# Cross-attention with a top-k search: the beginning projects batch 0 alone and threads batches 1 to 3 into the first groups of the loop

### What does this kernel compute?

```python
# B=4 batches, 256 queries, 1601 keys, 16 heads of 8, top-k = 800 of 1601
Q = (layernorm(x) @ Wq.T + bq), K = (ctx @ Wk.T + bk), V = (ctx @ Wv.T + bv)   # split into heads
scores = Q @ K^T / sqrt(8)
keep the 800 highest scores of each row, softmax over them, times V
x = x + attn @ Wo.T + bo
x = x + FFN(layernorm(x))      # 8 experts, argmax router, exact gelu, layernorm
```

### Which lines change?

Batch 0 is projected alone; its parts are stored and loaded again at once, and the first scores wait for it alone. Batches 1 to 3 are projected by instructions placed between the evictions and sign counts of groups 0 and 1. Their query parts and the last of their key parts are made by GpSimd, between its steps for group 0. The two sets of buffers for this take other places in SBUF. The fp32 copy of the keys (`kf`) is gone: VectorE forms the residual from PSUM. The keys carry a bias of minus their projected mean, so that no mean of a row has to be subtracted from its scores; the two small matmuls and the copy for that mean are gone. The values of four chunks are evicted by one instruction in place of four. `SHIFT`, the deviations of a row by which its centred scores are lifted, is 0.5 in place of 1.0. The loop from iteration 3 on and the experts' layer are as they were.

```diff
-SHIFT = 1.0
+SHIFT = 0.5
...
+        kres = [arena[:, G * NK:G * NK + NK]] + [cT[b % 2] for b in range(1, B)]
...
+            query_rows(0)
+            key_rows(0)
+            sp.wait_ge(s_pout[0], stored(0))
+            sp.wait_ge(s_cset, 1)
+            stacked(0)
+            stacked(1)
+            inputs(2)
...
+                if s <= 1:
+                    query_rows(s + 1)
+                    key_rows(s + 1)
+                if s == 0:
+                    inputs(3)
...
+                if s == 1:
+                    query_rows(3)
+                    key_rows(3)
...
+            def query_parts(b):
+                pool.wait_ge(s_qf, b + 1)
+                if b >= 2:
+                    pool.wait_ge(s_pout[b % 2], stored(b - 2))
+                q, (q0, q1, q2), r = qf[b % 2], qp[b % 2], qres[b % 2]
+                pool.tensor_copy(q0, q)
+                pool.drain()
+                pool.tensor_tensor(r, q, q0, ALU.subtract)
+                pool.drain()
+                pool.tensor_copy(q1, r)
+                pool.drain()
+                pool.tensor_tensor(q2, r, q1, ALU.subtract).then_inc(s_qp, 1)
+            def key_remainder(b):
+                pool.wait_ge(s_k1, b + 1)
+                pool.tensor_tensor(kp[b % 2][2], kres[b], kp[b % 2][1], ALU.subtract).then_inc(s_kp, 1)
...
-            pool.wait_ge(s_st0, B)
+            query_parts(1)
+            pool.wait_ge(s_st0, 1)
             for s in range(1, NG):
                 g = s - 1
                 first_step(g, 0)
                 first_step(g, 1)
+                if g == 0:
+                    key_remainder(1)
+                    search_starts(1)
                 after_first(g)
                 second_step(g, 0)
+                if g == 0:
+                    query_parts(2)
                 second_step(g, 1)
                 after_second(g)
                 third_step(g, 0)
+                if g == 0:
+                    key_remainder(2)
                 third_step(g, 1)
+                if g == 0:
+                    search_starts(2)
                 highest(g)
+                if g == 0:
+                    query_parts(3)
+                    key_remainder(3)
+                    search_starts(3)
...
-                    act.activation(kf[b % 2], psf[:, 0:NK], ACT.Identity, bias=bkc[:])
-                    act.activation(kp[b % 2][0], psf[:, 0:NK], ACT.Identity, bias=bkc[:]).then_inc(s_kc, 1)
+                act.activation(kp[b % 2][0], ps_keys(b), ACT.Identity, bias=kbias[b % 2][:]).then_inc(s_kc, 1)
...
-            for s in range(1, NG):
+            counts(0, 0, 0)
+            key_first(1)
+            input_deviation(2)
+            score_deviation(1)
+            count(0, 0, 2)
+            key_second(1)
+            count(0, 0, 3)
+            input_T(2)
+            counts(0, 1, 0)
+            counts(0, 1, 1)
+            key_first(2)
+            score_deviation(2)
+            counts(0, 2, 0)
+            key_second(2)
+            input_deviation(3)
+            counts(0, 2, 1)
+            input_T(3)
+            counts(0, 3, 0)
+            counts(0, 3, 1)
+            counts(1, 0, 0)
+            key_first(3)
+            score_deviation(3)
+            counts(1, 0, 1)
+            key_second(3)
+            for r in range(1, 4):
+                counts(1, r, 0)
+                counts(1, r, 1)
+            for s in range(3, NG):
...
+            def key_residual(b):
+                dve.wait_ge(s_kc, b + 1)
+                dve.scalar_tensor_tensor(kres[b], ps_keys(b), kbias[b % 2][:], kp[b % 2][0],
+                                         ALU.add, ALU.subtract).then_inc(s_kr, 1)
...
+            x_statistics(0)
+            norm_x(0)
+            copy_moments(0)
+            dve.wait_ge(s_w, 16 * NW)
+            dve.wait_ge(s_const, 16 * NCONST)
+            copy_moments_by_k(0)
...
-            for s in range(NG):
+            norm_x(1)
+            copy_moments(1)
+            copy_values(1, 0, 8, s_va, s_vac)
+            copy_moments_by_k(1)
+            scale_queries(1)
+            dve.drain()
+            evict(0, 0)
+            mask_covariance(1)
+            copy_values(1, 8, KC, s_vb, s_vbc)
+            evict(0, 1)
+            copy_spread(1)
+            copy_variance(1)
+            x_statistics(2)
+            key_residual(1)
+            evict(0, 2)
...
+            key_residual(3)
+            dve.drain()
+            dve.memset(ps_parts, 0.0).then_inc(s_pz, 1)
+            for s in range(2, NG):
```

More of the change, by code:

```diff
@@ L84, in build @@
         y = [sb(f"y{i}", [P, NK]) for i in range(2)]
-        drop = [sb(f"drop{i}", [P, NK], BF16) for i in range(G)]
+        drop_all = sb("drop", [P, G, NK + 1], BF16)
+        drop = [drop_all[:, k, 0:NK] for k in range(G)]
         signs = sb("signs", [P, G, NK], mybir.dt.int8)
@@ L136, in build, with __init__, take @@
         row1 = sb("row1", [1, P])
-        eps5, eps12 = sb("eps5", [P, 1]), sb("eps12", [P, 1])
+        eps5 = sb("eps5", [P, 1])
         ps = es.enter_context(nc.psum_tensor("ps", [P, 8, 512], F32))
         psf = ps[:].rearrange("p a b -> p (a b)")
+        class Room:
+            def __init__(self, *areas):
+                self.areas, self.used = areas, [0] * len(areas)
+            def take(self, n, dt=F32):
+                for i, area in enumerate(self.areas):
+                    if self.used[i] + n <= area.shape[1]:
+                        at = self.used[i]
+                        self.used[i] += n
+                        return area[:, at:at + n] if dt == F32 else area[:, at:at + n].bitcast(dt)
+                raise AssertionError("no room")
+        set_a = Room(arena[:, SN:SN + 2 * PN], drop_all[:].rearrange("p k n -> p (k n)").bitcast(F32))
+        set_b = Room(arena[:, 2 * G * NK:SN], heads_q[:], parts[0][:])
+        sets = [set_a, set_b]
+        wq, wk, wv, bvb, blocks = (set_a.take(D) for _ in range(5))
+        cT = [r.take(NK) for r in sets]
+        cx = [r.take(KC * (D + 1)).rearrange("p (c d) -> p c d", c=KC) for r in sets]
+        kp = [[r.take(NK // 2 + 1, BF16)[:, 0:NK] for _ in range(3)] for r in sets]
+        qres = [r.take(L) for r in sets]
+        qp = [[r.take(L // 2, BF16) for _ in range(3)] for r in sets]
+        var, sig = ([r.take(QT * H).rearrange("p (t h) -> p t h", t=QT) for r in sets] for _ in range(2))
+        stats = [r.take(QT * 6).rearrange("p (t s) -> p t s", t=QT) for r in sets]
+        agg = [r.take(QT * 2).rearrange("p (t s) -> p t s", t=QT) for r in sets]
+        rstd = [r.take(QT) for r in sets]
+        kb = [r.take(1) for r in sets]
+        xin = [r.take(QT * D).rearrange("p (t d) -> p t d", t=QT) for r in sets]
+        xnT = [r.take(L) for r in sets]
+        qf = [r.take(L) for r in sets]
+        t1, krow, nkrow = ([r.take(D) for r in sets] for _ in range(3))
+        gram = [r.take(D + 1) for r in sets]
+        xn, zq = xin, qres
+        cov = [a[:, 0:D] for a in gram]
+        kbias = [sb(f"kbias{i}", [P, 1]) for i in range(2)]
+        kres = [arena[:, G * NK:G * NK + NK]] + [cT[b % 2] for b in range(1, B)]
         used = [0]
@@ L242, in build @@
         s_w = sem("s_w")
-        s_pin = [sem(f"s_pin{i}") for i in range(2)]
+        s_pct = [sem(f"s_pct{i}") for i in range(2)]
+        s_px = [sem(f"s_px{i}") for i in range(2)]
+        s_pcx = [sem(f"s_pcx{i}") for i in range(2)]
         s_va = sem("s_va")
@@ L390, in stacked @@
                     sp.wait_ge(s_x, XN * (n - HR + 1))
+                if n >= H and n % H == 0:
+                    sp.wait_ge(s_pout[n // H % 2], stored(n // H))
                 if n >= 1:
@@ new lines, in inputs, with query_rows @@
+                if b == 0:
+                    for dst, src in ((wk, WkT), (ident[:], ident_in)):
+                        sp.dma_start(dst, src).then_inc(s_w, 16)
+                sp.dma_start(cT[i], ctxT[b * D:b * D + D, :]).then_inc(s_pct[i], 16)
+            def query_rows(b):
+                rows = slice(b * H * PART, (b + 1) * H * PART)
+                sp.wait_ge(s_qp, b + 1)
+                for g in range(3):
+                    dst = q_parts[g][rows, :].rearrange("(r j) q -> r j q", j=3)
+                    for j in range(3):
+                        sp.dma_start(dst[:, j, :], qp[b % 2][g]).then_inc(s_pout[b % 2], 16)
@@ L425, in _, with key_rows @@
+            def key_rows(b):
+                rows = slice(b * H * PART, (b + 1) * H * PART)
+                sp.wait_ge(s_kp, b + 1)
+                dst = k_parts[rows, :].rearrange("(r j) k -> r j k", j=3)
+                for j in range(3):
+                    sp.dma_start(dst[:, j, :], kp[b % 2][j]).then_inc(s_pout[b % 2], 16)
             inputs(0)
-            for dst, src in ((ident[:], ident_in), (wq, WqT), (bkc[:], column(bk)),
+            for dst, src in ((wq, WqT), (wv, WvT), (bkc[:], column(bk)),
@@ new lines, in key_second, with score_deviation @@
+            def key_second(b):
+                act.wait_ge(s_kr, b + 1)
```

(193 more changed lines are left out.)

274 lines of the change are left out of this document (75 added, 199 removed).

### What did one profiled run look like?

The page is one execution under the profiler, slowest core; times in us unless marked ns, Lnnn a source line. Parts: engine busy times, 40 slices in busy tenths (PEclk is TensorE's granted clock), DMA queues, the critical chain, the costliest instruction groups (busy, mean ns, idle before and its releaser), DMA issues.

```text
span 1330.2 us, 22021 instructions
## 1 busy us (share of the span) xinstructions
PE 947.5 (71%) x6040; PEld 571.8 (43%) x6040; DVE 1132.0 (85%) x3239; ACT 1098.2 (83%) x1661; POOL 819.1 (62%) x2108
## 2 busy tenths in 40 slices
PE   5852276777777777777777667727776777789897
PEld 4630143344444444444444334414443444456676
DVE  3756999999999999999999999989999999977123
ACT  2328899999999999999999999959999999972310
POOL 3005767777777777777777777775666666760102
PEclk9965556655555555555555665556656666568899
DMA  5730111110111111111111111101111111300000
GB/s 140 222 125 10 17 17 18 18 18 17 18 17 17 18 17 16 14 15 16 17 20 18 17 15 17 18 8 17 18 18 17 17 17 18 71 12 9 7 0 16
DMA packets 74010, 37.35 MB, mean 28 GB/s; under 512 B 44653, under 2 KB 67202, under 8 KB 73866
## 3 DMA queue, kind: packets, MB, share of 16 engines
q1 hardware_dynamic: 73866, 35.78, 14.0%
HBM read 27.88 MB, written 7.87 MB: 27 GB/s over the span
## 4 chain that ended last, share of the span: by engine, by line
DVE 31%; ACT 30%; PE 15%; issue 11%; DVEq 7%; POOLq 3%; POOL 2%; SPq 1%; DMA 0%; ACTq 0%
ACT signs L724 24%; DVE cand L1367 8%; DVE y L1361 6%; ACT arena L735 5%; DVEq L1364 5%; DVE arena L1543 5%; PE ps L979 5%; DVE drop L1570 3%; PE ps L1085 3%; PE ps L961 2%; PE ps L964 2%; DVE cand L1382 2%; DVE top L1375 2%; PE ps L919 1%; DVE hit L1388 1%
## 5 line engine op out<-in xcount | busy, mean ns | idle before, releaser
L724 ACT ACTIVATE signs<-arena,trial 128x1601 int8<-128x1601 f32 x512 | 832.3, 1646 | 24.5 <-POOL trial L597 14.4
L961 PE MATMUL ps<-qst,kst 74*128 74x256 bf16 (+1 forms) x832 | 308.1, 379 | 182.8 <-DVE drop L1570 85.6
L964 PE MATMUL ps<-ident_b,drop 128*128 128x128 bf16 (+1 forms) x1664 | 311.5, 289 | 0.0
L1367 DVE MAX8 cand<-y 128x8 f32<-128x228 f32 (+1 forms) x896 | 279.8, 383 | 10.2
L735 ACT ACTIVATE arena<-ps 128x512 f32<-128x512 f32 (+1 forms) x448 | 225.7, 579 | 52.8 <-PE ps L964 52.1
L1543 DVE TENSOR_SCALAR_CACHE_REDUCE arena<-ps,shift 128x1601 f32<-128x1601 f32 x128 | 240.4, 1878 | 24.8 <-PE ps L1011 18.2
L1361 DVE SCALAR_TENSOR_TENSOR y<-arena,trial 128x1601 f32<-128x1601 f32 x128 | 241.2, 1884 | 7.6 <-ACT signs L724 5.2
L964 PEld LDWEIGHTS ps<-ident_b,drop 128*128 128x128 bf16 (+1 forms) x1664 | 225.8, 136 | 41.9
L542 POOL TENSOR_SCALAR trial<-sgn,nunit,base 128x1 f32<-128x1 f32 x128 | 108.1, 856 | 211.2 <-ACT signs L724 211.2
L979 PE MATMUL ps<-arena,V_all 128*9 128x256 f32 (+1 forms) x1664 | 218.2, 604 | 15.7 <-ACT arena L735 14.2
L961 PEld LDWEIGHTS ps<-qst,kst 74*128 74x128 bf16 (+1 forms) x832 | 113.1, 136 | 264.7 <-issue 120.6
(11 more groups left out here) (190 smaller groups left out, 1226.4 us busy)
## 6 DMA issues: line engine op xcount, KB each, us to landing
kst<-k_parts SPq DMA_DIRECT2D x192, 75.0 KB
k_parts<-arena SPq DMA_DIRECT2D x12, 400.2 KB, 4.2
arena<-in_ctxT SPq DMA_DIRECT2D x4, 800.5 KB
arena<-in_ctx SPq DMA_DIRECT2D x4, 768.0 KB
qst<-q_parts SPq DMA_DIRECT2D x192, 12.0 KB
q_parts<-arena SPq DMA_DIRECT2D x36, 64.0 KB, 1.6
qst<-tops SPq DMA_DIRECT2D x128, 0.5 KB
V_all<-in_W SPq DMA_DIRECT2D x1, 1536.0 KB
```

The source lines that it names most:

```text
L724: act.activation(signs[:, k, :], S_at(g, k), ACT.Sign, bias=trial[:, col(t)], scale=-1.0, accum_out=sgn[r % 2][:, col(t)]).then_inc(s_cnt[ ...
L961: pe.matmul(ps_x(x)[0:m, q:q + L], kst[0:3 * PART + 2, n % HR, c * P:c * P + m], qst[0:3 * PART + 2, n % HR, :], start=True, stop=False)
L964: mm = pe.matmul(ps_x(x)[0:m, q + t * P:q + t * P + P], drop[h * QT + t][:, c * P:c * P + m], ident_b[:], start=False, stop=(t == QT - 1))
L1367: dve.max(cand[:, k, 8 * i:8 * i + 8], y[k % 2][:, i * SEG:e])
```

### How fast was the old version?

| What | Value |
|---|---|
| Time, median of 3 runs | 1334.73 us (1332.81 to 1337.5) |
| The profiled execution | 1332.0 us, its span 1330.2 us |
| Busy: TensorE, VectorE, ScalarE, GpSimd | 947.5, 1132.0, 1098.2, 819.1 us |
| Sign count (L724), mean of one, 512 of them | 1646 ns |
| Eviction of a score tile (L1543), mean of one, 128 of them | 1878 ns |
| Parts of the keys to HBM, from issue to landing | 4.2 us |
| Mean granted clock of TensorE over the span | 0.612 |

### Did it help?

Faster: a run takes 1.7% less time than it did.

The changed kernel takes 1311.91 us (median of 4 runs, 1309.86 to 1314.17), against 1333.77 us for the kernel before on the same chip. The ratio is 0.9833, with a 95% interval of 0.9806 to 0.9859: 22 us faster, about half of what was forecast. The profiled execution took 1311.95 us, its span 1310.2 us.

A forecast was written before the change was run, and what follows sets the result against it. The prediction took ScalarE to set the loop's pace (562.04 of 574 us busy), VectorE close behind, so earlier sign counts shorten the kernel: 1334.7 - 29 (earlier start) - 13 (tied row) = 1293 us, range 1277 to 1313.

The forecast's parts named there:

- the beginning: Start of the kernel up to group 2: its sign counts begin near 129 us in place of 157.7, 29 us gained.
- a tied row: Between 860 and 900 us VectorE repairs a row with two equal scores at its threshold; probably goes, 13 us counted.
- the first count starts some 47 us earlier: Before the loop: first scores at 41 us and first sign count at 45 us, in place of about 92.
- the work of batches 1 to 3: In groups 0 and 1: ScalarE's key passes return 10 us, small ones some 2, in-order queue waits 3 to 10.
- The waits in GpSimd's queue: In the fill: VectorE's and GpSimd's in-order queues add 3 to 10 us, GpSimd's key remainders standing between group 0's steps.
- the bisection: In threshold search: a skewed row's threshold falls below zero, 48 rounds cost over 120 us; slower by over 0.3%: 0.04.

### Why the forecast had the direction right and the size wrong

The forecast was 1293 us with a range of 1277 to 1313; the kernel took 1311.9 us, 22 us faster than before (ratio 0.9833, 0.9806 to 0.9859), just inside the range. The forecast summed 29 us from the beginning and 13 us from a tied row. Measured by the starts of exact selections, the beginning gave 7.5 us and the row 19.4. That the time is inside the range was luck in part: the repair that went was worth 6 us more than was counted, and with other pairings of keys and lift, told below, it stayed or doubled.

**Right: the first count starts some 47 us earlier.** Batch 0 alone is ready, stored and loaded back so that the first count starts at 41.7 us instead of 92.0 us, 50.3 us earlier. The forecast had it at 45 us.

**Wrong: that the work of batches 1 to 3 gives back only 12 us of passes and 3 to 10 us of waits.** This is the step that failed. The counts of group 2 were to start near 129 us; they start at 148.4 us. From the first count to the exact selection of group 2 the kernel before takes 94 us and the changed one 137 us. With the projections of the three batches left out, it is 95 us, and the kernel takes 1273.6 us. The projections cost 42 us in the fill where about 18 were counted, so of 50 us won at the first count 7.5 us are left at group 2. That is the main cause of the small gain: the beginning was not taken away, it was moved into the fill and made longer.

The error was to price them by ScalarE's passes, about 3.2 us per batch. Their length is that of a chain: moments, values, spread and variance pass between TensorE and VectorE, then the keys' matmuls (5.1 us for batch 2), ScalarE's first part (1.6 us) and VectorE's residual (1.9 us), and only then the next batch's moments (5.9 us), because keys, values and moments now share four banks of PSUM and the moments wait for the residual. In the kernel before the keys had the banks that the scores take later, VectorE had no wait in front of its residuals, and a batch took 16.7 us. The new pieces take 20.7 us per batch when run alone before the first scores, and 29.5 us among the groups.

Two reorderings speak for the chain and against its rivals. With all of group 0's tiles evicted before the rest of batch 1, group 0 got through its counts 6 us earlier, and the kernel took 1310.9 us, no change. With VectorE's 18.4 us of waits for the keys partly filled by evictions and a selection, the first selection came 7 us earlier, the last residual 2 us later (its keys' matmuls took 5.0 us at a granted clock of 0.59 in place of 3.0 us at 1.00), and the kernel again took 1310.9 us. VectorE had time to give; the last residual ended at 114.5 us in the changed kernel, at 115.9 and 116.6 us in the reordered ones. That second result also felled my own reading of the idle time of VectorE as the price.

The waits in GpSimd's queue, put at 3 to 10 us, did come: VectorE waited 5.2 us for batch 2's query parts, made behind GpSimd's steps for group 0, and ScalarE 6.5 us for the next trial of group 1, which stood behind the remainder of batch 3's keys. The second wait is 6.5 us in both reordered kernels too, and in all three the counts of group 2 start 23 to 25 us after it. No run took GpSimd's step of group 1 ahead of that remainder, so what it would give stays open.

How much of the 29.5 us per batch is due to sharing the banks, to slower matmuls and to GpSimd's queue no run separates. The traces show sizes: with the first wait for GpSimd gone a batch took 25.4 us (group 0's tiles first), and the keys' matmuls took 5.6 and 5.1 us at granted clocks of 0.53 and 0.58 but 3.0 us at 1.00, the latter for batch 3 and for all three when projected one after the other.

The page "PSUM — Partial Sum Buffer" of the Trainium skill says, under "Engine vs sequencer instructions", that the queues of ScalarE, VectorE and GpSimd are strictly first in, first out. The trace agrees: ScalarE stood 13.5 us before the keys of batch 2, though GpSimd had the next trial of group 0 ready at 76.4 us, 10 us before those keys came. With group 0's tiles first that wait was 2.9 us and the kernel took as long, so this wait alone cost nothing in the end.

**Right that it went, 6 us too small, and its reason not borne out: the tied row.** 13 us were counted. Its repair is absent after, and 19.4 us come in between groups 22 and 25. The reason given was that centred scores with half the lift are smaller at the threshold and so rounded finer. The lift alone, in the kernel before, left the repair in place and took 1335.7 us (ratio 0.9996, 0.9975 to 1.0018). Centring with the full lift had two repairs at other rows and took 1351.2 us, slower than the kernel before (ratio 1.0101, 1.0053 to 1.0148). Only both together had none. Within the change the lift is worth 39 us, and without it the change would have been a loss. That finer rounding makes ties rarer is not shown by these four pairings of keys and lift, with one, one, two and no repairs; that the ties depend on both parts is. For these inputs it was luck that the pairing chosen had none.

**Not foreseen: 5 us go back late.** From group 25 to 31 the kernel before takes 209.0 us and the changed one 213.9 us, for the same work. The granted clock of TensorE was 0.59 in that stretch before and 0.52 after. In the five other traces without a repair there the same groups took 208 and 209 us at 0.59 and 0.60, 211 and 212 us at 0.57 and 0.55, and 213 us at 0.52, so the time goes with the clock. That the change lowered the clock is not shown: the one at 0.60 was the changed kernel with VectorE's waits filled. The rows show the stretch, its length, the busy time of TensorE, of its weight loads, of VectorE, ScalarE and GpSimd, then the clock, the DMA share and GB/s; first the kernel before, then the changed one:

```profile
981.00:1190.00 209.00, 153.78 (x1029) 91.01 (x1029) 194.33 (x575) 202.87 (x310) 140.05 (x391) 0.59 0.15 26
```

```profile
955.00:1169.00 214.00, 166.25 (x1042) 98.74 (x1040) 195.12 (x576) 205.44 (x313) 153.02 (x395) 0.52 0.15 25
```

**Did not come: the bisection.** The risk of a row whose threshold falls below zero at half the lift, put at about 1420 us, did not show; no bisection is in the trace.

The sum of the trace: 7.5 us up to group 2, 1.3 lost up to group 22, 19.4 at the tie, 4.9 lost after it, together 20.7 us, where the two profiled executions differ by 20.0 us.

### What carries over to other kernels?

Work moved into a pipeline's fill is not priced by the busy time it adds to the pacing engine, but by its longest dependent chain, with the buffers and the in-order queues that it now has to share; compare the time from the first item to full pace, with the moved work and without it. Leaving that work out in one run gives its price directly, here 38 us, where reordering it gave nothing. And where a kernel has a rare slow path that depends on rounding, count its visits in both traces before crediting a change of layout or order, since one visit here costs 19 us.

### What did the runs show of the hardware that I had not expected?

**The spread between runs goes with TensorE's clock.** The kernel with the filled waits took 1301.04 us at a mean granted clock of 0.638 and 1316.09 us at 0.585; the kernel before, on the same chip, 1329.46 us at 0.611 and 1342.26 us at 0.579. The clock of a stretch is between its two levels, 1.2 and 2.4 GHz. In the execution of 1301.04 us a group takes 33.5 us on average from group 2 to group 30, and from group 25 to 31 it needs 208.7 us:

```profile
950.00:1158.00 208.00, 150.98 (x1029) 89.23 (x1029) 193.81 (x571) 202.42 (x310) 138.35 (x389) 0.60 0.15 26
```

In the changed kernel's profile a group takes 34.1 us in long stretches, and ScalarE's exponentials wait longer for the matmuls of the mask, 41.8 us in all and 23.8 us in the execution of 1301.04 us. A kernel whose busiest engines are VectorE and ScalarE still varies by some 1% along with TensorE's clock (1301 to 1316 us, 1329 to 1342 us), and an experiment of one run could have been misread by that much.

**GpSimd and VectorE hold each other up.** VectorE's selection pass takes 1.88 us, but one of them 3.27 us, while GpSimd formed a key remainder. Two timelines of the changed kernel, VectorE's and then GpSimd's:

```profile
118.88 3.27 DVE L1493 SCALAR_TENSOR_TENSOR y<-arena,trial 128x1601 f32<-128x1601 f32 x1
```

```profile
117.45 3.02 POOL L686 TENSOR_TENSOR arena<-arena 128x1601 bf16<-128x1601 f32 x1 [11.15 <-ACT arena L784]
120.43 1.87 POOL L694 TENSOR_SCALAR unit<-arena 128x32 f32<-128x32 f32 x1
```

GpSimd's small pass, 0.32 us at another place, took 1.87 us and ended as VectorE's pass did. The selection takes two inputs from SBUF, both times the score tile. The "GPSIMD Engine Reference" of the Trainium skill, under "1. Specifications", says that GpSimd shares its SBUF interfaces with VectorE and contends with VectorE instructions that have two SBUF inputs; by that rule this is what is to be expected, and the trace agrees, with 1.4 us lost on one side and 1.5 us on the other. The same subtraction took VectorE 1.82 us and GpSimd 3.02 us.
